# A graph network with a spectral basis: the loop over trips written out, signs of the minors counted on GpSimd, their sum taken early

## What was changed

GpSimd now counts the agreements of sign itself, a minor at a time, in `passed`, and keeps three minors instead of 129; the last batch of four diagonals is split in two, the last two reflections take two minors each, and the tests of size move by one minor. VectorE's three passes over all minors are gone. TensorE's sum over the rows moves from behind the turned constants to the start of level 2, into a bank of the feature products (`passedP` is their `madeP`), and the products wait for its being read. In the layers the loop over three trips is written out on every engine (SyncE's too), with waits and addresses that are constants. TensorE and ScalarE follow the new batches of diagonals by the same `CUTS`.

```diff
 BATCH = 4
+CUTS = list(range(0, N - BATCH + 1, BATCH)) + [N - 2, N]
@@ spectral_basis, GpSimd @@
-    polynomials = sb("polynomials", [N, N + 1, SHIFTS])
+    polynomials = sb("polynomials", [N, 3, SHIFTS])
+    agree = sb("agree", [N, SHIFTS])
+    passed = sb("passed", [N, SHIFTS])
...
+            def minor(i):
+                return polynomials[:, i % 3, :]
+
+            def next_minor(m):
+
+                pool.wait_ge(diag_kept, 1 + max(b for b in range(len(CUTS)) if CUTS[b] <= m))
+                here = D[:, m:m + 1].to_broadcast([N, SHIFTS])
...
+                part = c.done(nc.gpsimd.tensor_tensor(weighted[:], grid[:], here, ALU.subtract))
+                c.done(nc.gpsimd.tensor_tensor(minor(m + 1), minor(m - 1), nE2[:, m - 1:m].to_broadcast([N, SHIFTS]), ALU.mult))
                 c.until(part)
+                c.step(nc.gpsimd.tensor_tensor(weighted[:], weighted[:], minor(m), ALU.mult))
+                c.step(nc.gpsimd.tensor_tensor(minor(m + 1), minor(m + 1), weighted[:], ALU.add))
+
+            def count_sign(m):
+
+                c.step(nc.gpsimd.tensor_tensor(agree[:], minor(m + 1), minor(m), ALU.mult))
+                c.step(nc.gpsimd.tensor_scalar(agree[:], agree[:], 0.0, None, ALU.is_gt))
+                last = nc.gpsimd.tensor_tensor(passed[:], passed[:], agree[:], ALU.add)
+                if m < N - 1:
+                    c.step(last)
+                else:
                     last.then_inc(coarse_ready, 1)
...
-                if m % RESIZE == 4:
+                if m % RESIZE == 3:
...
+            def minors_of_step(k):
+                lag = CUTS[1] + 1
+                if k < REFLECTIONS - 2:
+                    return [k - lag] if k >= lag else []
+                first = REFLECTIONS - 2 - lag
+                return [first + 2 * (k - REFLECTIONS + 2), first + 2 * (k - REFLECTIONS + 2) + 1]
 
             def reflect(k, remaining, parity):
                 now = k + 1
                 pool.wait_ge(tail_ready, now)
                 nc.gpsimd.tensor_tensor(open_tail[:], tail, below[:, now:now + 1], ALU.mult).then_inc(open_tail_ready, 1)
-                if k > BATCH:
-                    next_polynomial(k - BATCH - 1)
+                for m in minors_of_step(k):
+                    next_minor(m)
                 pool.wait_ge(inverses_ready, now)
                 nc.gpsimd.tensor_tensor(open_gain[:], inverses[:, 1:2], below[:, now:now + 1],
                                         ALU.mult).then_inc(open_gain_ready, 1)
-                if now % BATCH == 0:
-                    take_diagonal(k // BATCH)
-                elif k > 0 and k % BATCH == 0:
-                    square_edges(k // BATCH - 1)
-                if k > BATCH:
-                    keep_size(k - BATCH - 1)
+                if k in CUTS[1:]:
+                    square_edges(CUTS.index(k) - 1)
+                for m in minors_of_step(k):
+                    count_sign(m)
+                    if m < N - 8:
+                        keep_size(m)
+                if now in CUTS:
+                    take_diagonal(CUTS.index(now) - 1)
 
             every_reflection(reflect)
-            take_diagonal(N // BATCH - 1)
-            square_edges(N // BATCH - 1)
-            for m in range(REFLECTIONS - BATCH - 1, N):
-                next_polynomial(m)
-                if m < N - 1:
-                    keep_size(m)
+            for m in range(minors_of_step(REFLECTIONS - 1)[-1] + 1, N):
+                next_minor(m)
+                count_sign(m)
+                if m == N - 4:
+                    take_diagonal(len(CUTS) - 2)
+                    square_edges(len(CUTS) - 2)
@@ spectral_vectors, TensorE @@
             for level in range(LEVELS):
+                if level == 2:
+                    pe.wait_ge(passed_ready, 1)
+                    pe.matmul(passedP[:, 0:1], a[:], ones[:, 0:1], start=True, stop=True).then_inc(passed_summed, 1)
                 pe.wait_ge(joins_ready, level + 1)
...
             turn(pe)
-
-            pe.wait_ge(passed_ready, 1)
-            pe.matmul(outP[:, 0:1], a[:], ones[:, 0:1], start=True, stop=True).then_inc(passed_summed, 1)
+            pe.wait_ge(passed_read, 1)
             multiply(pe)
@@ spectral_vectors, VectorE @@
-            t.step(V.tensor_tensor(q[:], polynomials[:, 1:N + 1, :], polynomials[:, 0:N, :], ALU.mult))
-            t.step(V.tensor_scalar(negative[:], q[:], 0.0, None, ALU.is_gt))
-            t.step(V.reduce_sum(count[:], negative[:].rearrange("p i s -> p s i"), AX_X))
             for r in range(SHIFTS):
...
-                    t.step(V.scalar_tensor_tensor(a[:], order[:], count[:, r:r + 1], a[:], ALU.is_ge, ALU.add))
+                    t.step(V.scalar_tensor_tensor(a[:], order[:], passed[:, r:r + 1], a[:], ALU.is_ge, ALU.add))
             v.sem_inc(passed_ready, 1)
             v.wait_ge(passed_summed, 1)
-            t.step(V.tensor_scalar(col(LO), outP[:, 0:1], WIDE, LOW, ALU.mult, ALU.add))
+            V.tensor_scalar(col(LO), passedP[:, 0:1], WIDE, LOW, ALU.mult, ALU.add).then_inc(passed_read, 1)
+            v.wait_ge(passed_read, 1)
@@ layers, every engine @@
-        with engine.Fori(0, TRIPS - 1) as i:
-            following = engine.snap(i + 1)
+        for trip in range(TRIPS - 1):
             for _, _, (name, s), ahead in body:
-                stage(s, following if ahead else i, name)
+                stage(s, trip + 1 if ahead else trip, name)
```

More of the change, by code:

```diff
@@ L182, in _ @@
             g.done(nc.gpsimd.memset(half_power[:], -0.5))
+            g.done(nc.gpsimd.memset(passed[:], 0.0))
             g.step(nc.gpsimd.memset(polynomials[:, 0, :], 1.0))
@@ L186, in take_diagonal @@
             def take_diagonal(b):
-                columns = slice(b * BATCH, (b + 1) * BATCH)
-                pool.wait_ge(matrix_ready, (b + 1) * BATCH)
+                columns, many = slice(CUTS[b], CUTS[b + 1]), CUTS[b + 1] - CUTS[b]
+                pool.wait_ge(matrix_ready, CUTS[b + 1])
                 if b > 1:
                     pool.wait_ge(diag_kept, b - 1)
-                nc.gpsimd.tensor_tensor(diagonal[b % 2][:], M[:, columns], ident[:, columns], ALU.mult).then_inc(diag_masked, 1)
+                nc.gpsimd.tensor_tensor(diagonal[b % 2][:, 0:many], M[:, columns], ident[:, columns],
+                                        ALU.mult).then_inc(diag_masked, 1)
@@ L194, in square_edges @@
             def square_edges(b):
-                columns = slice(b * BATCH, (b + 1) * BATCH)
-                pool.wait_ge(edges_ready, min((b + 1) * BATCH, REFLECTIONS))
+                columns = slice(CUTS[b], CUTS[b + 1])
+                pool.wait_ge(edges_ready, min(CUTS[b + 1], REFLECTIONS))
                 c.step(nc.gpsimd.tensor_tensor(nE2[:, columns], E[:, columns], E[:, columns], ALU.mult))
                 c.step(nc.gpsimd.tensor_scalar(nE2[:, columns], nE2[:, columns], 1.0e-30, -1.0, ALU.max, ALU.mult))
-            def next_polynomial(m):
-                new, now, old = (polynomials[:, i, :] for i in (m + 1, m, max(m - 1, 0)))
-                pool.wait_ge(diag_kept, m // BATCH + 1)
+            def minor(i):
+                return polynomials[:, i % 3, :]
@@ L205, in next_polynomial @@
+            def next_minor(m):
+                pool.wait_ge(diag_kept, 1 + max(b for b in range(len(CUTS)) if CUTS[b] <= m))
+                here = D[:, m:m + 1].to_broadcast([N, SHIFTS])
                 if m == 0:
-                    c.step(nc.gpsimd.tensor_tensor(new, grid[:], D[:, 0:1].to_broadcast([N, SHIFTS]), ALU.subtract))
+                    c.step(nc.gpsimd.tensor_tensor(minor(1), grid[:], here, ALU.subtract))
                     return
-                part = c.done(nc.gpsimd.tensor_tensor(weighted[:], grid[:], D[:, m:m + 1].to_broadcast([N, SHIFTS]), ALU.subtract))
@@ L209, in next_polynomial @@
-                c.done(nc.gpsimd.tensor_tensor(new, old, nE2[:, m - 1:m].to_broadcast([N, SHIFTS]), ALU.mult))
+                part = c.done(nc.gpsimd.tensor_tensor(weighted[:], grid[:], here, ALU.subtract))
+                c.done(nc.gpsimd.tensor_tensor(minor(m + 1), minor(m - 1), nE2[:, m - 1:m].to_broadcast([N, SHIFTS]), ALU.mult))
                 c.until(part)
-                c.step(nc.gpsimd.tensor_tensor(weighted[:], weighted[:], now, ALU.mult))
-                last = nc.gpsimd.tensor_tensor(new, new, weighted[:], ALU.add)
@@ L214, in next_polynomial @@
                     last.then_inc(coarse_ready, 1)
-                    return
-                c.step(last)
             def keep_size(m):
-                new, now = (polynomials[:, i, :] for i in (m + 1, m))
                 middle = slice(SHIFTS // 2, SHIFTS // 2 + 1)
-                if m % RESIZE == 4:
+                new, now = minor(m + 1), minor(m)
+                if m % RESIZE == 3:
                     c.step(nc.gpsimd.tensor_scalar(reach[:, 0:1], now[:, middle], now[:, middle], 1.0e-37, ALU.mult, ALU.add))
@@ L225, in keep_size @@
```

(56 more changed lines are left out.)

1 line of the change is left out of this document (removed).

## What the kernel has to compute

```python
deg = jnp.sum(A, axis=0) + jnp.sum(A, axis=1) - jnp.diagonal(A)
L_norm = d_inv_sqrt[:, None] * (jnp.diag(deg) - A) * d_inv_sqrt[None, :]
_, U = jnp.linalg.eigh(L_norm)                       # layer 0
h = relu(einsum('mn,bnd->bmd', U.T, x) @ W1 + b1)
x = layernorm(x + einsum('nm,bmd->bnd', U, h @ W2 + b2))
# layer 1: two relu(adj @ (x @ Wg) + bg), then LSTMs over windows of 1, 2, 3 and 4 nodes
# layer 2: masked attention with leaky scores; layer 3: masked attention with 4 heads
```

## The kernel as it stood

| | |
|---|---|
| median of 3 runs | 1349.13 us (1346.92 to 1349.48) |
| the profiled execution's own time | 1349.69 us |
| its span | 1348.0 us |
| busy: TensorE matmul, VectorE, ScalarE, GpSimd | 1068.0, 987.8, 807.0, 308.2 us |
| reflections end; eigenvectors end | about 384 us; about 543 us |
| mean granted TensorE clock | 0.928 |

### One profiled run, no edit

How to read it: one execution, slowest core, us unless ns; L and a number is a source line. 1 busy time by engine, 2 the same in 40 slices (tenths; PEclk the granted TensorE clock), 3 DMA queues, 4 the chain that set the end, 5 groups by cost and what they waited for, 6 DMA issues and landing times.

```text
span 1348.0 us, 23938 instructions
## 1 busy us (share of the span) xinstructions
PE 1068.0 (79%) x6223; PEld 881.1 (65%) x6223; DVE 987.8 (73%) x4612; ACT 807.0 (60%) x2953; POOL 308.2 (23%) x1149
## 2 busy tenths in 40 slices
PE   6887777777757640899887899887899887999785
PEld 4666666666646530679766679766689666689564
DVE  7888888888862999545678645679655779556777
ACT  4555555555533320477777677777677786677785
POOL 4444445454560000101110201110211111111201
PEclk9999999999998675899988999988999988999887
DMA  4000000000000540200000300000300000000001
GB/s 132 1 1 1 1 2 1 1 1 2 1 0 1 140 126 0 63 1 1 1 0 2 96 1 1 1 1 9 88 1 1 1 1 19 14 1 2 1 1 32
DMA packets 45237, 25.46 MB, mean 19 GB/s; under 512 B 1921, under 2 KB 44066, under 8 KB 45090
## 3 DMA queue, kind: packets, MB, share of 16 engines
q1 hardware_dynamic: 45090, 23.81, 6.2%
HBM read 15.42 MB, written 8.39 MB: 18 GB/s over the span
## 4 chain that ended last, share of the span: by engine, by line
PE 34%; DVE 12%; ACT 9%; issue 3%; POOL 1%; DVEq 0%; POOLq 0%; ACTq 0%
PE P L1181 12%; PE P L1129 6%; PE P L1189 6%; PE P L1134 2%; ACT x L1283 2%; ACT S L1351 2%; DVE stats L1390 2%; PE P L1243 2%; DVE S L1462 2%; DVE top L1467 1%; DVE t L1480 1%; PE P L1198 1%; PE P L1227 1%; POOL t L1117 1%; ACT t L1331 1%
## 5 line engine op out<-in xcount | busy, mean ns | idle before, releaser
L1110 POOL TENSOR_TENSOR rstd<-variance,minus_half 128x4 f32<-128x4 f32 x64 | 64.5, 1007 | 434.1 <-DVE variance L1400 434.1
L282 PE MATMUL productP<-M,ident_tail 128*128 128x127 f32 (+63 forms) x254 | 87.3, 441 | 61.2 <-DVE M L409 61.0
L1181 PE MATMUL P<-t,WihT 128*128 128x128 f32 (+1 forms) x832 | 119.4, 290 | 10.0 <-POOL t L1117 10.0
L1189 PE MATMUL P<-step_h,WhhT 128*128 128x128 f32 (+2 forms) x768 | 123.4, 304 | 0.0
L1303 ACT ACTIVATE gate_i<-P,half_bias 128x128 f32<-128x128 f32 (+3 forms) x160 | 69.1, 432 | 88.4 <-PE P L1189 65.3
L1181 PEld LDWEIGHTS P<-t,WihT 128*128 128x128 f32 x832 | 109.9, 191 | 13.6 <-POOL t L1117 12.9
L282 PEld LDWEIGHTS productP<-M,ident_tail 128*128 128x128 f32 x254 | 63.7, 311 | 81.9 <-DVE M L409 81.9
L1189 PEld LDWEIGHTS P<-step_h,WhhT 128*128 128x128 f32 x768 | 108.9, 191 | 4.5 <-DVE step_h L1433 0.7
L277 PE MATMUL tailP<-ident_tail 128*128 128x128 f32 (+63 forms) x254 | 87.7, 443 | 19.7 <-DVE ident_tail L393 8.6
L1420 DVE SCALAR_TENSOR_TENSOR gate_i<-gate_i,gate_g 128x128 f32<-128x128 f32 (+2 forms) x96 | 38.6, 402 | 84.2 <-ACT gate_g L1303 84.2
L1351 ACT ACTIVATE S<-S,ntop 128x128 f32<-128x128 f32 x256 | 98.6, 391 | 0.0
(11 more groups left out here) (331 smaller groups left out, 3043.6 us busy)
## 6 DMA issues: line engine op xcount, KB each, us to landing
x_here<-x SPq DMA_DIRECT2D x16, 256.0 KB, 3.0
xin<-x SPq DMA_DIRECT2D x16, 256.0 KB, 2.9
feature_products<-made SPq DMA_DIRECT2D x16, 256.0 KB, 2.4
xw<-feature_products SPq DMA_DIRECT2D x16, 256.0 KB, 3.2
out<-y SPq DMA_DIRECT2D x16, 256.0 KB, 2.3
W<-L_gnn_W SPq DMA_DIRECT2D x3, 64.0 KB
Wqkv<-L_gnn_W SPq DMA_DIRECT2D x1, 192.0 KB
Wg<-L_gnn_Wg SPq DMA_DIRECT2D x2, 64.0 KB
```

The costliest lines, as they stand in the source:

```text
L282: pe.matmul(productP[:, remaining], tails, M[:, remaining], start=True, stop=True).then_inc(product_ready, 1)
L1110: nc.gpsimd.tensor_tensor(rstd[s][:], variance[s][:], minus_half[:], ALU.pow).then_inc(S_("rstd_ready"), 1)
L1181: last = pe.matmul(place, c["WihT"][:, p - 1, gate * H:(gate + 1) * H], sources(s, p, t), start=bank not in fresh, stop=not t, skip_group_ ...
L1189: last = pe.matmul(gate_place(s, p, t, gate), c["WhhT"][:, p - 1, gate * H:(gate + 1) * H], step_h[s][:, 0:G * windows(p)], start=False, s ...
```

## A guess before measuring

Where the eigenvectors are built, the kernel was taken as bound by VectorE's idle wait for TensorE's sum. Eigenvectors, counting with tail, and layers summed as 1349 - 31 + 5.5 - 5 = 1318.5 us; predicted 1318, 8 in 10 between 1307 and 1327.

## On the chip

The kernel now needs 1.3% less time.

| | before | changed |
|---|---|---|
| median | 1348.81 us (1346.92 to 1349.48, 4 runs) | 1330.59 us (1329.40 to 1334.48, 4 runs) |
| ratio | | 0.9872, 95% interval 0.985 to 0.9895 |
| the profiled execution's own time, span | 1349.69, 1348.0 us | 1334.48, 1332.6 us |
| GpSimd busy, instructions | 308.2 us, 1149 | 395.2 us, 1534 |
| last update of M (end of the reflections) | starts 384.1 us | starts 403.9 us |

The kernel is 18.2 us faster, at 1330.59 us, where the forecast was 1318 us with a range from 1307 to 1327. The profiled execution of the changed kernel is the slowest of its four; between the two profiles lie 15.4 us, and the stages part them as follows.

A forecast was written before the change was run, and what follows sets the result against it.

The forecast's parts named there:

- The waiting removed at the eigenvectors: Where the eigenvectors are built: three wide passes gone, TensorE's sum issued at level 2, bisection near 402 not 433: -31 us.
- Nothing behind it: At ScalarE's join: the norm would come near 507 us, still behind the last feature product at about 495.
- GpSimd's counting: In the reflections: a sign adds three operations of 0.22 us to a minor, about 0.9 us with waits; +5 us in all.
- the new work fits into GpSimd's idle time: In a reflection, GpSimd idles 0.94 and 0.35 us before its two opening operations; the added work was to fit there.
- Where squared edges, sign and size test meet: In the reflections: about 2.2 us of GpSimd work against some 1.8, sixteen times; part of the +5 us.
- smaller delays: In the reflections, beside the sixteen places where GpSimd's work does not fit: unsized, inside the +5 us.
- VectorE's wait for the last minors: After the reflections: four minors of seven operations replace six of four behind the wait of 8.01 us: +0.5 us.
- The layers: In the layers' loop over trips: two jumps of 2.9 us would be 5.8, mostly not won; -5 us for all trips.
- The other side: GpSimd's three added operations on the chain of all 127 reflections, 0.4 us each: +51 us, about 1364 us; slower 0.03.

## Review

### Why the prediction was wrong

**The waiting removed at the eigenvectors: right, in size too.** VectorE stood 24.75 us for TensorE's sum over the rows, a small product queued behind the basis and the constants, after 7.6 us of wide passes. The forecast was 31 us less from there to the lowest shift. Measured from the last minor to that shift: 40.51 us before, 9.56 after, 30.95 less. Nothing behind it took it back: ScalarE still waited 9.29 us for the norm. The move of that sum alone, with the counting left on VectorE, took the kernel to 1324.93 us, 23.4 us less.

**GpSimd's counting: the term that failed.** The sum had +5 us for the reflections; the profile has +19.8 (last update of M from 384.1 to 403.9 us). That is the main cause of the missing gain: with the three sign operations taken out of the reflections and nothing else changed (the counts are then incomplete), the last update came at 386.19 us, 17.75 earlier, and the kernel took 1310.21 us. The step that failed was that the new work fits into GpSimd's idle time (0.94 us before the one opening operation, 0.35 before the other), but for 2.2 us of work against 1.8 of room in sixteen reflections. By these figures alone the term was 16 x 0.4 = 6.4 us and not the 5 that went into the sum. Four things were in the 19.8 us, by the distances between reflections (9, 3, 5 and 2.6 us), and a fifth behind them:

- Where squared edges, sign and size test meet, GpSimd was late, as forecast, but by more: the reflection behind such a one was 0.49 to 0.66 us longer on average, fifteen times, about 9 us.
- Four reflections later, where squared edges meet the sign and the rescaling, it was 0.13 to 0.31 us, about 3 us; the forecast had at most its unspoken "smaller delays" for this. The test of size and the rescaling moved to other minors took 9.5 us away in all (1321.16 us against 1330.59).
- Elsewhere the work did fit, and each reflection was 0.01 to 0.09 us longer all the same, some 5 us over all. The forecast had no such term. VectorE's operations of one reflection were 63 ns longer in sum, against 20 ns without the counting. With two operations that do nothing put into GpSimd's idle time the reflections ended 1.4 to 2 us later; with three, which left it almost none, 8.4 us later. So idle time of 0.94 us was not 0.94 us to be filled: near its end the cost set in. Whether the longer operations come of the two engines' overlap alone or also of GpSimd's coming late was not parted.
- The last two reflections take two minors each and count their signs, so that GpSimd comes late to the operation that VectorE waits for: 3.97 and 4.20 us instead of 2.8, about 2.6 us. The forecast had looked at these minors only as work taken off the tail. With single minors there the reflections ended 2.0 us earlier and the tail 0.8 later.
- Behind the reflections VectorE's wait for the last minors grew from 8.01 to 9.09 us, where 0.5 was forecast.

**The layers: the size near, the reasoning not borne out.** The forecast was 5 us less, worked out from looped trips 197.9 us apart and a last one, on constants, at 197.5: most of the cost of the loop was held not to be won. The loop written out alone took 1341.71 us, 6.6 less. But trips on constants do not settle at 197.5 us. In the seven profiles with all trips written out the last one took 194.2 to 194.5 us, in the five with the loop 197.5 to 197.6, though its own code is the same in both; PE's granted clock over it is 0.97 and 0.94. So the last trip of the looped kernel was no measure of what a written-out one takes. In the profile of the changed kernel 3.3 of the layers' 5.3 us lie in this trip, and that the forecast's 5 us came out near is in part luck. Why a trip gets the lower clock is open.

**The sum again, by what was measured:** 1348.8 - 31.0 + 19.8 + 1.1 - 6.6 = 1332.1, against 1330.6 measured (the last term is the loop written out alone); by the two profiles alone, -31.0 + 20.9 and -5.3 in the layers are the 15.4 us between their spans.

**The other side:** the prediction's way to a slower kernel, 0.4 us in every reflection, was the right place to look and too much: on average it was 19.8 / 127 = 0.16 us.

### What to carry to other kernels

Idle time of a helper engine in a tight cycle is a deadline and not a store: work put into it costs as soon as the engine comes to its operation late, and somewhat before. Look for the steps in which several periodic jobs meet, give them different phases, and sum the cycle there and not on average. And when an engine waits for one small product queued behind long work, move the product first and measure that by itself: here it was worth 23.4 us alone, more than the whole change. The waiting engine's own work (here the counting of signs) then fits best into a wait of its own that is left, where nobody waits for it: with 122 of the 128 minors counted by VectorE during its wait for GpSimd's last ones, the early product and the written-out loop, the kernel took 1312.72 us where the change took 1330.59.

### What the runs showed of the hardware

- A wide operation of VectorE stops a small one of GpSimd that starts under it until it ends: 0.22 us became 2.15 us under a 128x1952 product of two tiles (2.19 us) and 1.12 us under a comparison with a scalar (1.18 us), and stayed 0.21 to 0.22 us under a reduction (3.41 us), each seen in one stretch of one trace. Cut into eight pieces, the same product let GpSimd's operations through at 0.27 to 0.40 us each. The Trainium skill says this of the two engines in SBUF — State Buffer, "Who interferes with whom": an operation of VectorE with two inputs in SBUF, and the fast mode that a comparison with a scalar can enter, contend with GpSimd for a shared pair of ports, the one that comes first keeps it for its whole length, and a reduction does not contend. The traces here agree in all three cases.
- In the reflections VectorE's operations of 0.08 to 0.3 us, 18 in each, were 63 ns longer in sum where GpSimd was busy 69% of the time (242 us of 350) and not 49% (171 us). That this is the same effect in the other direction is likely and not shown.
- The two jumps of the layers' loop stood as 2.91 and 2.77 us of issue on VectorE's side of the chain. With the loop written out alone, the two trips after the first were 0.2 and 3.8 us shorter (198.06 and 197.94 us before, 197.84 and 194.17 after), so a jump's figure is not what its removal gives.
- TensorE's granted clock fell at the same places of every trip but not as far in each: in two trips of one execution with the same instructions 0.66 and 0.83 in the same ten microseconds, and the trips took 197.84 and 194.17 us. Full speed is 2.4 GHz of its two levels, 1.2 and 2.4; a share of 0.66 mixes them. What sets the phase is open.
